# Where SP loads edge-row pairs and stores finished pairs in the third stage of a two-layer graph kernel

## Chip, cores and metric

One core of one Trainium2 chip. The metric is device time in microseconds (us) of one execution; the kernel before was run three times, and one further execution was profiled. Names: PE is TensorE (matmul), PEld its weight loads, DVE VectorE, ACT ScalarE, POOL GpSimd, SP the sync engine, which here only issues DMAs and waits.

## The reference, cut to what matters

50,000 nodes of 128 features (fp32), 25,000 edges sorted by destination, with 32 edge attributes each. Two graph layers, each followed by a residual and a layer norm. The change lies in the second layer alone:

```
i, j = src, dst                                   # of each edge
msg  = x[j] + (edge_attr @ We + be)               # 25000 x 128
agg  = segment_sum(msg, i, num_segments=50000)
h    = (1 + eps) * x + agg
out  = relu(h @ W1 + b1) @ W2 + b2
out  = layernorm(out) * gamma + beta
x    = layernorm(x + out)
```

The first layer (a relational layer: 32 relations over 8 basis matrices) makes the `x` that is read here.

## The kernel before, in words

The kernel has three stages. Stage 1 makes the first layer's messages of all edges and writes them to DRAM. Stage 2 goes over the nodes in 98 groups of 512 (4 tiles of 128), sums the messages and writes the rows `x1_rows`; meanwhile POOL scatters the edges' rows (source, destination, attributes) into `edge_rows`, ordered by source. Stage 3 is the second layer, again in 98 groups, and holds the change.

In stage 3 each engine runs its own function `stage3(k, u)` once per step i = 6k + u, in the order in which it is written. Within a step, each piece of work belongs to a group that is behind by a fixed lag: `node_group(k, u, lag)` (line 409) gives the group i - lag as `(k, u)`, as a number, and whether it exists. Nothing ties the steps of different engines together but semaphores. `each` (line 389) peels the first 18 steps and the last ones, and runs the middle in a loop of 6 steps per turn.

Two kinds of group pass through the stage. An *edge group* is 256 ordered edges. Two of them, an even and the following odd one, make a pair and share one buffer `m2_pairs[:, u // 2]` (three buffers, so a buffer is used again six steps later):

- SP, line 633, in even steps: loads the pair's edge rows (72 KB), for group i and i + 1. It first waits (line 631) until the store of the buffer's last pair has landed, `m2_stored`.
- PE, lag 2: waits for the load (`edges_loaded`), transposes the attributes (line 1416); ACT copies them (line 1588); PE multiplies by We (line 1459).
- POOL, lag 3: waits for the load, gathers `x1_rows` for the group with two indirect DMAs (line 803).
- DVE, lag 4: adds the two (line 1186) and raises `m2_summed`.
- SP, lag 5, in even steps: waits for the pair's second group (line 625), and stores the pair's messages (264 KB) to `sum_rows` (line 627).

A *node group* is 512 nodes. It is a window of edge messages for each of its four tiles and its own rows:

- SP, lag 9: in the steps in which group i - 7 is even (odd steps) it waits for the store of that pair to have landed (line 613), that is for the store that it issued one step before. Then it waits for a free slot (`sum3`), reads window starts into registers (for two groups at a time, in even steps) and issues four window loads of 66 KB each from `sum_rows` (line 584); then it waits for POOL's `xb3` and loads the 256 KB of node rows (line 458).
- DVE, lag 11: makes the 0/1 matrix that sums a window (line 1106).
- PE, lag 12: sums (lines 1447, 1449); ACT copies (line 1611); PE, lag 13: W1 (line 1437); ACT: relu (line 1594); PE, lag 14: bias and W2 (lines 1425, 1428).
- ACT, DVE and POOL, lags 14 to 16: squares (line 1577), statistics (lines 1196, 1201, 1207, 1212), scaling (line 1177), POOL's copy with beta (line 813), the sum (line 1191), root, reciprocal and shift (lines 1604, 1223, 1225), normalisation (line 1508). ACT, lag 17: output store (line 1566).

Order in SP's step before: windows and nodes (lag 9), store of a finished pair (lag 5, even steps), load of a pair of edge rows (lag 0, even steps). So in an even step the load's wait asks for the store that was issued directly ahead of it: that of the pair i - 6, i - 5, whose buffer is the one that pair i, i + 1 takes.

Of the kernel before, what the change touches and what calls it, by code (L numbers as in the profile page):

```python
# [5 lines left out]
def gnn_two_layers(  # L6
# [42 lines left out]
    P = 128  # L49
    N, D = x.shape  # L50
# [4 lines left out]
    GP = T * P  # L55
    NG = -(-N // GP)
# [13 lines left out]
    MC = D + 4  # L70
# [4 lines left out]
    M2C = D + EC  # L75
# [13 lines left out]
    U = 6  # L89
# [3 lines left out]
    edge_rows = nc.dram_tensor("edge_rows", [ET * P, EC], f32).ap()  # L93
    sum_rows = nc.dram_tensor("sum_rows", [EROWS + NT * P, MC], f32).ap()
# [4 lines left out]
    with ctx:  # L99
# [3 lines left out]
        def sem(name):  # L103
            return ctx.enter_context(nc.semaphore(name))

        def sems(name, n):
            return [sem(f"{name}{i}") for i in range(n)]
# [112 lines left out]
        m2_pairs = xg[:, :, :, :].rearrange("p s t d -> p (s t d)")[:, 0:U * 2 * M2C]\  # L220
# [47 lines left out]
        wait_passed = sem("wait_passed")  # L268
# [89 lines left out]
        edges_loaded = sems("edges_loaded", U // 2)  # L358
# [3 lines left out]
        m2_summed = sem("m2_summed")  # L362
        x1_gathered = sems("x1_gathered", U)
        m2_stored = sems("m2_stored", U // 2)
# [19 lines left out]
        def need(eng, s, value):  # L384

            if not (isinstance(value, int) and value <= 0):
                eng.wait_ge(s, value)
# [14 lines left out]
        def back(k, u, d, U=U1):  # L402

            return k + (u - d) // U, (u - d) % U

        def valid(k, u, count, U=U1):
            return not isinstance(k, int) or 0 <= U * k + u < count

        def node_group(k, u, lag):


            k, u = back(k, u, lag, U)
            return k, u, U * k + u, valid(k, u, NG, U)
# [5 lines left out]
        def last(k, u):  # L419
            return isinstance(k, int) and U * k + u == NG - 1  # L420
# [17 lines left out]
        def stored2(s):  # L438

            return 16 * (NG // 2 + s)  # L440
# [12 lines left out]
        def fours_of(rows):  # L453
            return rows.rearrange("(p j) d -> p j d", j=4)

        def load_nodes(eng, k, u, dram, done):
            for rows, tiles in rows_and_tiles(dram, xin[:, u, :, :], k, u):
                eng.dma_start(tiles, rows).then_inc(done, 16)
# [4 lines left out]
        COMPACT = NT * P  # L463
# [19 lines left out]
        def _(sp):  # L483
# [85 lines left out]
            ok = sp.value_load(ok_i[0:1, 0:1], min_val=0, max_val=1)  # L569
# [3 lines left out]
            def window_starts(n, i, groups=1):  # L573

                _, starts = nc.values_load_multi_w_load_instructions(
                    win_row[0:1, n, bass.ds(i * T, groups * T)], engines=[sp.engine],
                    min_val=0, max_val=EROWS + NT * P - P,
                    skip_runtime_bounds_check_because="prefix counts of at most E edges, or a node tile's row")
                return starts

            def load_windows(starts, win, rows, done):

                for j in range(T):
                    sp.dma_start(win[:, j, :], rows[bass.ds(starts[j], P), :]).then_inc(done, 16)
# [13 lines left out]
            ok = sp.value_load(ok_i[0:1, 1:2], min_val=0, max_val=1)  # L598
# [3 lines left out]
            held = [None]  # L602

            def stage3(k, u):
                pk, pu, p, ok = node_group(k, u, 7 + LEAD)
                if ok:
                    if isinstance(p, int) and p == 0:
                        for s in range(2):
                            sp.wait_ge(rows_stored[s], stored2(s))
                        sp.wait_ge(m2_stored[0], 16)  # L610
                    ck, cu, c, ok = node_group(k, u, 7)
                    if ok and cu % 2 == 0:
                        sp.wait_ge(m2_stored[cu // 2], 16 * (ck + 1))
                        sp.sem_inc(wait_passed, 1)
                    need(sp, sum3, p - U + 1)
                    if u % 2 == 0 or isinstance(p, int) and p == 0:
                        held[0] = window_starts(1, p, 1 if u % 2 or last(pk, pu) else 2)
                    load_windows(held[0][-T:] if u % 2 else held[0][0:T], mwin[:, pu, :, :], sum_rows,
                                 windows_loaded[pu])
                    need(sp, xb3, p - U + 1)  # L620
                    sp.sem_inc(wait_passed, 1)
                    load_nodes(sp, pk, pu, x1_rows, nodes_loaded[pu])
                ck, cu, c, ok = node_group(k, u, 5)
                if ok and cu % 2 == 1:
                    sp.wait_ge(m2_summed, c + 1)
                    sp.sem_inc(wait_passed, 1)
                    sp.dma_start(fours_of(sum_rows[bass.ds(COMPACT + (c - 1) * 2 * P, GP), :]),
                                 m2_pairs[:, cu // 2, :, 0:MC]).then_inc(m2_stored[cu // 2], 16)
                if valid(k, u, NG, U) and u % 2 == 0:
                    c = U * k + u  # L630
                    need(sp, m2_stored[u // 2], 16 * k)
                    sp.sem_inc(wait_passed, 1)
                    sp.dma_start(m2_pairs[:, u // 2, :, D:M2C], fours_of(edge_rows[bass.ds(c * 2 * P, GP), :]))\
                        .then_inc(edges_loaded[u // 2], 16)

            each(sp, NG, 2 * U, stage3, U)
            for s in range(2):
                sp.wait_ge(rows_stored[s], 2 * stored2(s))
# [998 lines left out]
```

## Time and profile before

| | us |
|---|---|
| median of 3 runs (lowest, highest) | 1756.95 (1754.22, 1758.13) |
| the profiled execution's own time | 1751.46 |
| its span, first to last instruction | 1749.6 |
| mean granted TensorE clock over the span | 0.888 |
| PE busy | 1487.2 (85%) |
| DVE busy | 1280.0 (73%) |
| POOL busy | 966.4 (55%) |
| ACT busy | 806.1 (46%) |

The span is what the trace covers; the execution's own time has some 2 us around it. A granted clock of 1.0 is TensorE at 2.4 GHz. Busy shares are means over three stages with different limits, so the rows further down are taken stage by stage. SP's DMA-issuing instructions are not counted as busy; they are seen in its timeline, engine name SPq.

### The profile page before, as it was taken

To read this page: it belongs to the slowest core of one execution; us is meant where nothing else is said; L and a number is where in the kernel's file an instruction comes from. 1 tells how busy PE (TensorE), PEld (TensorE's weight loads), DVE (VectorE), ACT (ScalarE), POOL (GpSimd) and SP (SyncE) were. 2 spreads that over 40 slices of the span, in tenths; PEclk is the share of its full clock that TensorE was granted. 3 is DMA by queue.
4 is the path that set the end of the run, shared out by engine and by line. 5 is a ranking of instruction groups with operands and counts; after the bars stand their busy time and mean duration, and the time that the engine had idled before them with its cause. 6 is when DMAs were issued, how large, how long until landed. Compare 5 with 4: busy or idle time off the path is not lost.

```text
span 1749.6 us, 38362 instructions
## 1 busy us (share of the span) xinstructions
PE 1487.2 (85%) x8088; PEld 1027.8 (59%) x8088; DVE 1280.0 (73%) x5315; ACT 806.1 (46%) x2355; POOL 966.4 (55%) x1257
## 2 busy tenths in 40 slices
PE   0289999999999999996888899678888888888885
PEld 0255555555555555555666666457677676677774
DVE  0746666776666666766999999637787787877888
ACT  0013222233322222334666666426666666666676
POOL 4026555666565565635777677555555565555642
PEclk9969888888888888988999999779899898998998
DMA  5122222233222222316999999456677676766773
GB/s 96 26 58 62 59 63 59 63 68 65 60 59 60 60 64 59 66 43 169 269 267 261 259 264 265 126 149 178 178 182 185 169 190 177 186 182 172 189 192 108
DMA packets 434737, 236.52 MB, mean 135 GB/s; under 512 B 58158, under 2 KB 420687, under 8 KB 434640
## 3 DMA queue, kind: packets, MB, share of 16 engines
q1 hardware_dynamic: 261072, 129.46, 30.9%
q10 hardware_dynamic: 154752, 76.82, 15.1%
q0 software_dynamic: 18816, 29.33, 7.3%
q14 instruction: 82, 0.67, 0.1%
q8 instruction: 15, 0.25, 0.1%
HBM read 154.03 MB, written 81.46 MB: 135 GB/s over the span
## 4 chain that ended last, share of the span: by engine, by line


## 5 line engine op out<-in xcount | busy, mean ns | idle before, releaser
L1282 PE MATMUL bank<-basis_sb,xg_t 128*128 128x512 f32 x784 | 446.3, 721 | 12.0 <-DVE msgs L944 12.0
L1477 ACT ACTIVATE seeds<-bank,coef 128x128 f32<-128x128 f32 x588 | 167.5, 366 | 382.9 <-PE bank L1282 374.4
L944 DVE SCALAR_TENSOR_TENSOR msgs<-bank,coef,msgs 128x128 f32<-128x128 f32 x784 | 216.8, 342 | 86.3 <-PE bank L1282 85.1
L1282 PEld LDWEIGHTS bank<-basis_sb,xg_t 128*128 128x128 f32 x784 | 165.1, 222 | 194.8 <-issue 159.5
L714 POOL TENSOR_TENSOR seed_sum<-seeds 128x128 f32<-128x128 f32 x196 | 124.1, 639 | 270.1 <-ACT seeds L1477 244.6
L1508 ACT ACTIVATE marks<-marks,shift,rstd 128x128 f32<-128x128 f32 x588 | 256.5, 487 | 27.8 <-DVE shift L1225 20.1
L803 POOL DMA_INDIRECT xg<-x_rows,xg x196 | 206.8, 1055 | 108.0 <-DMA xg<-edge_rows 51.3
L783 POOL DMA_INDIRECT edge_rows<-edge_now,place_now x196 | 202.5, 1033 | 91.9 <-issue 46.8
L699 POOL DMA_INDIRECT xg<-in_x,src_now x196 | 189.8, 968 | 86.5 <-issue 45.7
L813 POOL TENSOR_TENSOR seeds<-marks,beta_sb 128x512 f32<-128x512 f32 x98 | 124.5, 1270 | 186.2 <-DVE shift L1225 170.9
L1447 PEld LDWEIGHTS bank<-self_diag,marks 128*128 128x128 f32 x784 | 132.0, 199 | 53.5 <-issue 53.5
L1106 DVE SCALAR_TENSOR_TENSOR marks<-count_up,group_start,marks 128x512 f32<-128x512 f32 x196 | 144.4, 737 | 20.2 <-DMA marks<-msg_rows 12.2
L1447 PE MATMUL bank<-self_diag,marks 128*128 128x128 f32 x784 | 155.6, 281 | 0.0
L1449 PE MATMUL bank<-marks 128*128 128x128 f32 x784 | 154.9, 280 | 0.0
L1382 PE MATMUL bank<-lhs_t,loop_sb 128*128 128x512 f32 x196 | 108.0, 633 | 33.4 <-ACT lhs_t L1531 27.8
L1385 PEld LDWEIGHTS bank<-marks 128*128 128x128 f32 x784 | 103.6, 193 | 47.4 <-issue 47.4
L1196 DVE BATCH_NORM_STATS2 st<-bank 128x6 f32<-128x128 f32 x196 | 48.3, 288 | 106.4 <-ACT srcs L1577 105.5
L1449 PEld LDWEIGHTS bank<-marks 128*128 128x128 f32 x784 | 122.8, 198 | 0.0
L1428 PEld LDWEIGHTS bank<-w_sb,act_t 128*128 128x128 f32 x784 | 118.7, 217 | 5.2
L1416 PE MATMUL bank<-ident,xg 128*33 128x128 f32 x196 | 44.3, 312 | 89.6 <-DMA xg<-edge_rows 58.0
L1428 PE MATMUL bank<-w_sb,act_t 128*128 128x128 f32 x784 | 118.8, 301 | 0.0
L1437 PE MATMUL bank<-lhs_t,w_sb 128*128 128x512 f32 x196 | 113.1, 661 | 4.2 <-ACT lhs_t L1611 4.2
(178 smaller groups left out, 2775.6 us busy)
## 6 DMA issues: line engine op xcount, KB each, us to landing
marks<-msg_rows SPq DMA_DIRECT2D x392, 66.0 KB
marks<-sum_rows SPq DMA_DIRECT2D x392, 66.0 KB
marks<-in_x ACTq DMA_DIRECT2D x97, 256.0 KB
x_rows<-marks ACTq DMA_DIRECT2D x97, 256.0 KB
marks<-x_rows SPq DMA_DIRECT2D x97, 256.0 KB
out<-marks ACTq DMA_DIRECT2D x97, 256.0 KB
msg_rows<-msgs SPq DMA_DIRECT2D x49, 264.0 KB, 3.2
sum_rows<-xg SPq DMA_DIRECT2D x49, 264.0 KB, 4.3
```

The costliest lines, as they stand in the source:

```text
L699: pool.indirect_dma_start(out=xg[:, u, j, :], out_offset=None, in_=x, in_offset=bass.IndirectOffsetOnAxis(ap=src_now[:, u, j:j + 1], axis= ...
L783: pool.indirect_dma_start(out=edge_rows, out_offset=bass.IndirectOffsetOnAxis(ap=place_now[:, s, j:j + 1], axis=0), in_=edge_now[:, s, j, ...
L803: pool.indirect_dma_start(out=m2(cu)[:, j, 0:D], out_offset=None, in_=x1_rows, in_offset=bass.IndirectOffsetOnAxis(ap=m2(cu)[:, j, D + EFR ...
L813: pool.tensor_tensor(xb[:, pu % 3, :, :], xin[:, pu, :, :], beta_sb[:, :].unsqueeze(1).to_broadcast([P, T, D]), ALU.add)\
L944: dve.scalar_tensor_tensor(out=msgs[:, s, j, 0:D], in0=of[:, (b % 4) * D:(b % 4 + 1) * D], scalar=coef[:, s, j, b:b + 1], in1=seed_sum[:, ...
L1106: dve.scalar_tensor_tensor(out=hot[:, u % 3, :, :], in0=count_up[:, :].rearrange("p (t n) -> p t n", n=P), scalar=group_start[:, bass.ds(i ...
L1282: pe.matmul((second_half[w] if half else first_half[j])[:, :], xg_t[:, u % 2, j * P:(j + 1) * P], basis_sb[:, 4 * half:4 * half + 4, :], s ...
L1428: ins = pe.matmul(bank[6 + s][:, j * D:(j + 1) * D], act_t[:, s, j * P:(j + 1) * P], w2_sb[:, :], start=False, stop=(j == T - 1), skip_gro ...
L1447: pe.matmul(b[:, j * P:(j + 1) * P], xin[:, pu, j, :], self_diag[:, :], start=True, stop=False, skip_group_check=True)
L1449: ins = pe.matmul(b[:, j * P:(j + 1) * P], mwin[:, pu, j, 0:D], hot[:, pu % 3, j, :], start=False, stop=True, skip_group_check=True)
L1477: ins = act.activation(seeds[:, j, b, :], first_half[j][:, b * D:(b + 1) * D], ACT.Copy, scale=coef[:, u % 2, j, b:b + 1])
L1508: ins = act.activation(res[:, u % 2, j, :], y[:, ys, j, :], ACT.Identity, scale=rstd[:, m, 0, j:j + 1], bias=shift[:, m, 0, j:j + 1])
```

## The change

In SP's `stage3`, the store and the load of pairs are moved ahead of the windows and nodes. The store keeps its lag of 5 and stands first in even steps. The load gets a lag of 1, so that it is issued for the same pair one step later, in odd steps, and stands first there. Its wait (`m2_stored` of its buffer, the same value) is kept. All other engines' code is the same.

```diff
             def stage3(k, u):
+                ck, cu, c, ok = node_group(k, u, 5)
+                if ok and cu % 2 == 1:
+                    sp.wait_ge(m2_summed, c + 1)
+                    sp.sem_inc(wait_passed, 1)
+                    sp.dma_start(fours_of(sum_rows[bass.ds(COMPACT + (c - 1) * 2 * P, GP), :]),
+                                 m2_pairs[:, cu // 2, :, 0:MC]).then_inc(m2_stored[cu // 2], 16)
+                ck, cu, c, ok = node_group(k, u, 1)
+                if ok and cu % 2 == 0:
+                    need(sp, m2_stored[cu // 2], 16 * ck)
+                    sp.sem_inc(wait_passed, 1)
+                    sp.dma_start(m2_pairs[:, cu // 2, :, D:M2C], fours_of(edge_rows[bass.ds(c * 2 * P, GP), :]))\
+                        .then_inc(edges_loaded[cu // 2], 16)
                 pk, pu, p, ok = node_group(k, u, 7 + LEAD)
                 if ok:
...
                     need(sp, xb3, p - U + 1)
                     sp.sem_inc(wait_passed, 1)
                     load_nodes(sp, pk, pu, x1_rows, nodes_loaded[pu])
-                ck, cu, c, ok = node_group(k, u, 5)
-                if ok and cu % 2 == 1:
-                    sp.wait_ge(m2_summed, c + 1)
-                    sp.sem_inc(wait_passed, 1)
-                    sp.dma_start(fours_of(sum_rows[bass.ds(COMPACT + (c - 1) * 2 * P, GP), :]),
-                                 m2_pairs[:, cu // 2, :, 0:MC]).then_inc(m2_stored[cu // 2], 16)
-                if valid(k, u, NG, U) and u % 2 == 0:
-                    c = U * k + u
-                    need(sp, m2_stored[u // 2], 16 * k)
-                    sp.sem_inc(wait_passed, 1)
-                    sp.dma_start(m2_pairs[:, u // 2, :, D:M2C], fours_of(edge_rows[bass.ds(c * 2 * P, GP), :]))\
-                        .then_inc(edges_loaded[u // 2], 16)
```

## Rows read from the trace of the kernel before

**Rows 1.** The page's 40 slices (43.7 us each), granted clock and DMA share.
```profile
PEclk9969888888888888988999999779899898998998
DMA  5122222233222222316999999456677676766773
```

**Rows 2.** Windows: length; busy (count) of PE, PEld, DVE, ACT, POOL; PEclk; DMA share; GB/s.
```profile
60.00:760.00 700.00, 663.17 (x2963) 376.48 (x2963) 471.97 (x1762) 196.86 (x657) 382.78 (x603) 0.83 0.26 59
760.00:1100.00 340.00, 295.67 (x1818) 220.15 (x1818) 307.55 (x1361) 210.28 (x493) 224.33 (x304) 0.98 0.88 234
...
1166.60:1681.20 514.60, 440.51 (x2807) 363.99 (x2805) 402.55 (x1772) 330.28 (x1012) 288.48 (x254) 0.92 0.69 180
1681.20:1735.20 54.00, 47.82 (x315) 38.28 (x313) 52.86 (x233) 41.88 (x131) 17.48 (x14) 1.00 0.59 160
```

**Rows 3.** Groups of PE instructions by line, 1166.6 to 1681.1 us; idle time before them last.
```profile
L1416 PE MATMUL bank<-ident,xg 128*33 128x128 f32 x172 | 37.0, 299 | 76.9 <-DMA xg<-edge_rows 51.4 <-issue 25.5
L1425 PE MATMUL bank<-b_rows,ones_row 96*128 96x512 bf16 x85 | 36.3, 427 | 0.0
```

**Rows 4.** Waits of SP's queue, 1166.6 to 1681.2 us: us in total, times, longest.
```profile
SPq L632 <- DMA sum_rows<-xg: 157.9, 42, 5.0
```

**Rows 5.** Timeline of SP's queue, one pair: start us, duration us, line, transfer, count.
```profile
1305.22 0.62 SPq L627 DMA_DIRECT2D sum_rows<-xg  x1
1310.46 0.59 SPq L633 DMA_DIRECT2D xg<-edge_rows  x1
1311.40 1.90 SPq L584 DMA_DIRECT2D marks<-sum_rows  x4
1313.57 0.38 SPq L458 DMA_DIRECT2D marks<-x_rows  x1
1314.82 1.91 SPq L584 DMA_DIRECT2D marks<-sum_rows  x4
1317.00 0.38 SPq L458 DMA_DIRECT2D marks<-x_rows  x1
1317.75 0.63 SPq L627 DMA_DIRECT2D sum_rows<-xg  x1
```

**Rows 6.** Timeline of PE, starts of steps with and without a wait.
```profile
1305.02 0.38 PE L1425 MATMUL bank<-b_rows,ones_row 96*128 96x512 bf16 x1
...
1313.01 0.48 PE L1416 MATMUL bank<-ident,xg 128*33 128x128 f32 x2 [3.43 <-DMA xg<-edge_rows]
1313.28 0.63 PE L1425 MATMUL bank<-b_rows,ones_row 96*128 96x512 bf16 x1
...
1319.61 0.38 PE L1425 MATMUL bank<-b_rows,ones_row 96*128 96x512 bf16 x1
...
1483.72 0.38 PE L1425 MATMUL bank<-b_rows,ones_row 96*128 96x512 bf16 x1
...
1488.45 0.38 PE L1425 MATMUL bank<-b_rows,ones_row 96*128 96x512 bf16 x1
```

**Rows 7.** From issue to landing: line 627 (store), then line 633 (load of edge rows).
```profile
DMA to landing us min/median/max: 3.5/4.3/5.3
...
DMA to landing us min/median/max: 2.3/2.5/2.9
```

**Rows 8.** Timeline of DVE, steps that follow each other without a wait.
```profile
1484.40 1.13 DVE L1177 SCALAR_TENSOR_TENSOR marks<-bank,rstd,gamma_sb 128x128 f32<-128x128 f32 x4 [0.47 <-issue]
1485.44 0.41 DVE L1186 TENSOR_TENSOR xg<-xg,bank 128x256 f32<-128x256 f32 x1
...
1494.00 1.13 DVE L1177 SCALAR_TENSOR_TENSOR marks<-bank,rstd,gamma_sb 128x128 f32<-128x128 f32 x4
```

**Rows 9.** DMA issues, 1166 to 1681 us: gathers of line 803, median us to landing last.
```profile
xg<-x_rows,xg POOLq DMA_INDIRECT x170, 3.0
```

**Rows 10.** Timeline of PE in the fill of stage 3.
```profile
1154.79 0.61 PE L1416 MATMUL bank<-ident,xg 128*33 128x128 f32 x2 [6.08 <-issue]
...
1166.28 0.53 PE L1416 MATMUL bank<-ident,xg 128*33 128x128 f32 x2 [2.84 <-issue]
```

## Prediction

> **What bounds the kernel now.** I read the slices of the page first, for the stages: the granted clock and the DMA share change character near slice 17 and slice 25 [rows 1]. The change touches only the last stage (the third: layer 1), so I cut the span by windows [rows 2]. Its steady part runs from 1166.6 to 1681.2 us. TensorE starts one group per step there, and the reader sees 85 starts of the bias matmul of line 1425 [rows 3]: 514.6 / 85 = 6.05 us per step. No engine fills that. PE is busy 440.5 us at a granted clock of 0.92, DVE 402.6 us, which is 4.74 us per step, and the DMA engines 0.69 of the time, which is 4.2 us per step [rows 2].
>
> Next come the waits. PE sat idle 76.9 us in front of line 1416, mostly until edge rows landed [rows 3]. The waits of SP's own queue show why they are late: in front of line 632, SP waits 157.9 us, in 42 pairs, for the store of line 627 to land [rows 4]. SP's timeline has the whole cycle of a pair [rows 5]: store at 1305.22, then nothing until the load of the next pair of edge rows at 1310.46 (5.24 us), then two steps' windows and nodes, then the next store at 1317.75. From load to store is 7.29 us and holds no long wait; a pair takes 2 x 6.05 = 12.11 us on average, so from store to load is 4.82 us on average. So SP is serial and never catches up: **the third stage is bound by SP's queue, and 4.8 of its 12.1 us per pair are a wait for a store to land.** The load lands 2.5 us later [rows 7], and PE, which was ready, starts within a few tens of ns of it, at 1313.01 [rows 6].
>
> PE pays twice. Between such waits it goes from step to step in 1488.45 - 1483.72 = 4.73 us, the matmul of line 1425 taking 0.38 us. The step with the wait took 1313.28 - 1305.02 = 8.26 us and the one after 6.33 us, line 1425 taking 0.63 us at first [rows 6]: 3.4 us of wait, and then a stretch at the lower level of the clock, 1.2 GHz, behind the idle time.
>
> **The change, part by part.** No instruction is added or dropped: 49 stores, 49 loads of edge rows and their waits stay; they are moved past four window loads and the node load of a step, all on SP's own queue. No other queue's order changes.
>
> The store goes to the head of the even step i. It waits for DVE's line 1186 of step i - 1, which ends some 2.1 us after PE's line 1425 of the same step (DVE at 1485.44 + 0.41 against PE at 1483.72) [rows 6, 8]. Behind that wait stand the step's windows and nodes. Windows loaded in step i are used by DVE in step i + 2 and nodes by PE in step i + 3, so a hold of 2.1 us is covered by at least one whole step.
>
> The load goes to the odd step i + 1, first. Its wait asks for the store issued in step i. Line 613, in the same odd step, asks for the same store already, so no new dependence appears for the windows. Between store and load SP now issues, by the durations of [rows 5]: the store and the preparation of the windows 0.62 + (1.25 - 0.38) = 1.49 us, four windows 2.18 us, the nodes and preparation 0.75 us, in all **4.42 us**. That hides most of the landing (4.82 us on average): 0.4 us of wait is left. Behind the load come 0.94 + 2.17 + 0.75 = 3.86 us. SP's pair becomes 4.82 + 3.86 = **8.7 us, or 4.34 us per step**, and never under 4.42 + 3.86 = 8.28 us. What was 12.1 us per pair is below what DVE and PE need, so SP stops being the bound.
>
> Is the edge load, a step later in SP's order, then late? With steps of 4.85 us, store 2.1 us after line 1425 of step i - 1, load 4.8 us after it, landed 2.5 us after that [rows 7]: 9.4 us. PE wants it for line 1416 of step i + 2, 0.2 us ahead of 3 x 4.85 = 14.6 us. It now arrives with PE waiting; it will have about 4.9 us to spare. Even queued behind a full node load (256 KB at the 180 GB/s of [rows 2] is 1.5 us) it is in time. POOL's gathers, one step behind PE, take 3.0 us to land [rows 9] and DVE sums a step later still; they have the same spare time.
>
> What is late next: DVE. Its own steps without a wait take (1494.00 - 1484.40) / 2 = 4.80 us from one line 1177 to the next [rows 8], against 4.73 for PE; its mean busy time is 4.74. PE's steps will follow DVE's. I take **4.85 us per step**: 4.80 from these rows and 0.05 for pairs in which SP or a gather still comes late. Bounds: 4.73 (PE's, a slight underestimate of DVE's) and 5.05 (one store landing in three late by 1 us beyond its 1.0 us of slack, or POOL's gathers slowing DVE). DMA: 4.2 us per step of transfer time is 0.87 of 4.85; the second stage ran at 0.88 over its whole length and at 9 tenths or more in its middle slices [rows 1, 2], so it fits, without much room.
>
> The sum: 85 x 4.85 = 412.3 us instead of 514.6, **102.3 us less**. The fill before 1166.6 has two waits of PE for edge rows, 6.08 and 2.84 us [rows 10]. They go in the same way; between nothing and 8.9 us I take 6, as some of it returns as waits for SP's windows. The drain behind 1681.2 (68.4 us), in which nearly all loads are done, and the stages ahead are untouched: 0. Together 108 us. Against the profiled execution's 1751.46 us (span 1749.6 and 1.9 around it) this gives 1643; the median of the runs shown, 1756.95, is 5.5 above that execution, so for a median I forecast **1647 us**. What this measurement can tell from no change is about 0.2%, 3.5 us.
>
> **Rival A, SP stays the bound because the store lands later.** The same bytes in less time load the DMA engines 0.87 instead of 0.69, and the store's landing, 3.5 to 5.3 us [rows 7], may stretch. Beyond L = 9.7 - 3.86 = 5.8 us it sets the pace. At L = 6.5 us a pair takes 10.4 us, a step 5.2: 85 x 5.2 = 442, 73 us saved, 5 in the fill, 1679 us. For it: the longest landings, 5.3 us, are near the limit. Against: the store is now issued behind one node load, as before, and the mean is a full 1 us below the limit. The Trainium skill (DMA: Bandwidth & Descriptors, Queues, rings and completion order) has a completion's semaphore land only after every earlier write of the same DMA engine, across its queues; by that rule output stores and gathers in flight count too, and a busier queue would bring this case. Chance 0.15.
>
> **Rival B, the clock.** In the first stage PE is busy 663 of 700 us and is granted only 0.83 [rows 2], without long idle times. If the third stage without its waits fell to that, a step would take 4.73 / 0.83 = 5.70 us, 485 us in all: 30 us saved and 6 in the fill, 1721 us. Against: in the tail, 54 us with PE busy 0.89 of the time, the clock is 1.00 [rows 2]. The Trainium skill (TensorE: Matmul & The Clock Gate, What's actually happening) holds that the lower clock is the idle default and activity lifts it; by that rule alone the step is the 4.85 us of my sum, and the first stage's row does not fit it plainly, which is why this case keeps a chance. 0.06.
>
> **Rival C, nothing gained.** If the hand-over from store to load were itself what the end waits for, however SP fills the time, the wait would only move: 1757 us. The slack worked out above (4.9 us for the load) speaks against it. Chance 0.02.
>
> **Rival D, slower.** The store's landing at the head of an odd step holds windows, nodes and edge rows together. If it takes more than 12.11 - 3.86 = 8.2 us, SP's pair is longer than now; at 8.8 us it is 12.7 us, 6.33 per step, 538 in all, 24 us more: 1781 us. No landing above 5.3 us is in the trace [rows 7]. Chance 0.02.
>
> **The numbers.** My forecast has 0.75; its own range is 1631 (4.73 us per step, 8.9 in the fill: 515 - 402 + 9 = 121 less, and a few us of scatter) to 1667 (5.05 us per step: 85 us and 3). Adding most of rival A, up to L = 6.8, gives 1631 to 1690. Rival B's end, C and D are outside. Faster by over 0.2%: A, B and mine, 0.96. Same: 0.02. Slower: 0.02.
>
> **What would show it.** In the profile after: SP's wait for the store shrinks from 3.8 us per pair to under 1 us, and SP then waits for DVE's line 1186 instead; from store to load about 4.4 to 5 us in SP's timeline, from store to store 9.7; PE's wait for edge rows at line 1416 gone; line 1425 starts every 4.8 to 4.9 us; granted clock in the stage near 1.0; DMA share about 0.86; DVE busy above 0.95 and the first two stages as before. The forecast is wrong if store to store stays near SP's own sum with long landings (A), if the clock stays below 0.9 with PE busy (B), or if PE still waits for edge rows (the slack was misjudged).

## The result, and the profile after

The changed kernel takes 1648.8 us in the median of 4 runs (1644.96 to 1654.64), the kernel before 1757.5 (1754.22 to 1758.4): a ratio of 0.939, 95% interval 0.935 to 0.942. The forecast was 1647 us, 1631 to 1690. Ratios, here and below, leave disturbed executions out, so one need not be the quotient of the medians beside it.

Windows of the changed kernel's trace, cut at the same places as before (start of the bias matmul of step 14, of step 99, and of the last step); columns as in [rows 2]:

```profile
1163.16:1574.11 410.95, 408.03 (x2808) 340.55 (x2806) 396.41 (x1769) 318.47 (x1011) 290.49 (x253) 1.00 0.88 226
1574.11:1628.70 54.59, 47.90 (x314) 38.28 (x312) 53.42 (x236) 42.28 (x133) 17.58 (x15) 1.00 0.55 147
1628.70:1643.10 14.40, 2.23 (x9) 1.85 (x9) 8.39 (x43) 6.35 (x19) 1.26 (x1) 0.50 0.21 67
```

The 85 steps take 410.95 us instead of 514.6 [rows 2]: 4.835 us per step instead of 6.05, and 103.7 of the span's 106.5 us. The first two stages (1114.3 us to the first load of edge rows, 1116.0 before) and the drain (69.0 us, 68.4 before) are as they were; the fill went from 50.6 to 48.9 us. PE is busy 99% of the steady part at a granted clock of 1.00, DVE 96%, the DMA engines are at 0.88 instead of 0.69.

SP's queue in the changed kernel: first its timeline over one pair (against [rows 5]; the store is line 609 now, the load line 615), then its waits from 1155 to 1575 us (against [rows 4]):

```profile
1353.48 0.63 SPq L609 DMA_DIRECT2D sum_rows<-xg  x1
1355.25 1.89 SPq L584 DMA_DIRECT2D marks<-sum_rows  x4
1357.41 0.39 SPq L458 DMA_DIRECT2D marks<-x_rows  x1
1358.17 0.59 SPq L615 DMA_DIRECT2D xg<-edge_rows  x1
1359.12 1.89 SPq L584 DMA_DIRECT2D marks<-sum_rows  x4
1361.29 0.38 SPq L458 DMA_DIRECT2D marks<-x_rows  x1
1363.70 0.63 SPq L609 DMA_DIRECT2D sum_rows<-xg  x1
```
```profile
SPq L608 <- DVE xg L1186: 49.3, 41, 2.4
SPq L614 <- DMA sum_rows<-xg: 1.6, 3, 0.8
```

From store to load hardly any gap waits for a landing any more: 4.69 us here, 4.53 on average, nearly all issue. The waits for the store to land fell from 157.9 us to 1.6. What SP waits for is the last gap, 1361.67 to 1363.70: DVE's line 1186, ahead of the next store. SP now runs ahead and is held back by DVE.

PE's timeline, starts of steps in the changed kernel (against [rows 6]), and DVE's (against [rows 8]):

```profile
1350.97 0.38 PE L1425 MATMUL bank<-b_rows,ones_row 96*128 96x512 bf16 x1
...
1355.70 0.38 PE L1425 MATMUL bank<-b_rows,ones_row 96*128 96x512 bf16 x1
...
1360.43 0.38 PE L1425 MATMUL bank<-b_rows,ones_row 96*128 96x512 bf16 x1
1365.40 0.41 PE L1416 MATMUL bank<-ident,xg 128*33 128x128 f32 x2
1365.65 0.38 PE L1425 MATMUL bank<-b_rows,ones_row 96*128 96x512 bf16 x1
1370.48 0.38 PE L1425 MATMUL bank<-b_rows,ones_row 96*128 96x512 bf16 x1
```
```profile
1351.76 1.12 DVE L1177 SCALAR_TENSOR_TENSOR marks<-bank,rstd,gamma_sb 128x128 f32<-128x128 f32 x4
1357.14 1.13 DVE L1177 SCALAR_TENSOR_TENSOR marks<-bank,rstd,gamma_sb 128x128 f32<-128x128 f32 x4 [0.44 <-issue]
1361.98 1.13 DVE L1177 SCALAR_TENSOR_TENSOR marks<-bank,rstd,gamma_sb 128x128 f32<-128x128 f32 x4
1366.73 1.13 DVE L1177 SCALAR_TENSOR_TENSOR marks<-bank,rstd,gamma_sb 128x128 f32<-128x128 f32 x4
```

No wait for edge rows stands before line 1416, and line 1425 takes 0.38 us everywhere. PE's steps have a period of six: three of 4.73 us, one of 5.2, two of 4.83 (the lines above show four of the six). DVE's step is long once in six (5.38 us, with 0.44 us marked "issue" ahead of line 1177), the length of one turn of its loop of six steps; its other steps take 4.68 to 4.84 us. The delay reaches PE through ACT, whose queue waits for DVE's line 1212 before it makes the copy (line 1611) that PE's line 1437 needs:

```profile
1361.03 0.30 ACT L1604 ACTIVATE sd<-mv,ln_eps 128x8 f32<-128x8 f32 x1 [0.97 <-DVE mv L1212]
1361.23 0.58 ACT L1611 ACTIVATE lhs_t<-bank 128x512 f32<-128x512 f32 x1
1361.95 1.10 PE L1437 MATMUL bank<-lhs_t,w_sb 128*128 128x512 f32 x2 [0.25 <-ACT lhs_t L1611]
```

Issues and landings in the changed kernel, 1163 to 1574 us (against [rows 7]):

```profile
sum_rows<-xg SPq DMA_DIRECT2D x42, 264.0 KB, 3.9
xg<-edge_rows SPq DMA_DIRECT2D x42, 72.0 KB, 3.2
```

The store lands in 3.9 us (median) instead of 4.3, the load in 3.2 instead of 2.5.

### The profile page after: what moved, and what is told of

The parts are those of the page before. It is cut to its first block, busy times and chain, and to the rows that moved or that the text cites. A ratio compares the mean times of both kernels' runs of the same rounds, so it can differ in the third digit from the quotient of the medians.

```text
span 1643.1 us, 38362 instructions
## 1 busy us (share of the span) xinstructions
PE 1460.9 (89%) x8088; PEld 1008.8 (61%) x8088; DVE 1275.7 (78%) x5315; ACT 793.3 (48%) x2355; POOL 970.0 (59%) x1257
## 4 chain that ended last, share of the span: by engine, by line
## 5 line engine op out<-in xcount | busy, mean ns | idle before, releaser
L803 POOL DMA_INDIRECT xg<-x_rows,xg x196 | 210.7, 1075 | 65.2 <-issue 48.7
L1447 PEld LDWEIGHTS bank<-self_diag,marks 128*128 128x128 f32 x784 | 128.0, 194 | 46.9 <-issue 46.9
L1177 DVE SCALAR_TENSOR_TENSOR marks<-bank,rstd,gamma_sb 128x128 f32<-128x128 f32 x392 | 110.4, 345 | 5.6 <-issue 5.4
L1437 PE MATMUL bank<-lhs_t,w_sb 128*128 128x512 f32 x196 | 104.8, 616 | 7.6 <-ACT lhs_t L1611 7.6
L1531 ACT ACTIVATE lhs_t<-bank 128x512 f32<-128x512 f32 x98 | 58.5, 597 | 105.0 <-PE bank L1385 51.1
L1428 PEld LDWEIGHTS bank<-w_sb,act_t 128*128 128x128 f32 x784 | 104.0, 193 | 3.8
L1428 PE MATMUL bank<-w_sb,act_t 128*128 128x128 f32 x784 | 104.2, 276 | 0.0
```

Of the source, the lines that this page charges most:

```text
L803: pool.indirect_dma_start(out=m2(cu)[:, j, 0:D], out_offset=None, in_=x1_rows, in_offset=bass.IndirectOffsetOnAxis(ap=m2(cu)[:, j, D + EFR ...
L1428: ins = pe.matmul(bank[6 + s][:, j * D:(j + 1) * D], act_t[:, s, j * P:(j + 1) * P], w2_sb[:, :], start=False, stop=(j == T - 1), skip_gro ...
L1447: pe.matmul(b[:, j * P:(j + 1) * P], xin[:, pu, j, :], self_diag[:, :], start=True, stop=False, skip_group_check=True)
```

## The experiments

In what follows theory S is that of the prediction: the third stage was bound by SP's serial queue, and the gain is the landing of the store that other issues now hide. The table gives the time per step of the steady part beside the whole times, since the first two stages, whose code is the same in every kernel here, differ by up to 25 us between executions: step 14 begins at 1147.7 us in e2's profile and at 1172.4 us in e9's. The steady part is the mean over the 85 steps from 14 to 99 in each run's trace, so those stages are not in it; "store to load" and "load to store" are means on SP's queue in that part.

| kernel | us, median | us per step | store to load | load to store | clock of the stage |
|---|---|---|---|---|---|
| before | 1757.5 | 6.05 | 4.67 | 7.47 | 0.92 |
| changed | 1648.8 | 4.84 | 4.53 | 5.14 | 1.00 |
| e1 load moved only | 1738.4 | 5.86 | 7.20 | 4.53 | 0.93 |
| e2 store moved only | 1634.5 | 4.84 | 4.51 | 5.14 | 1.00 |
| e3 store in the middle | 1705.9 | 5.51 | 4.09 | 6.92 | 0.97 |
| e4 load last | 1650.1 | 4.85 | 7.42 | 2.30 | 1.00 |
| e5 load two steps late | 1912.7 | 7.91 | 4.55 | 11.33 | 0.82 |
| e6 before, nine matmuls more | 1807.4 | 6.69 | 4.16 | 9.03 | 1.00 |
| e7 changed, three squared | 1631.8 | 4.73 | 4.49 | 4.89 | 1.00 |
| e8 changed, two issues more | 1645.3 | 4.87 | 4.63 | 5.11 | 1.00 |
| e9 before, five matmuls more | 1743.6 | 5.91 | 4.26 | 7.52 | 1.00 |
| e10 changed, five issues more | 1711.0 | 5.57 | 4.61 | 6.55 | 0.96 |
| e11 before, three squared | 1743.0 | 5.93 | 4.30 | 7.56 | 0.93 |
| e12 changed again | 1647.9 | 4.83 | 4.51 | 5.12 | 1.00 |

Beside e1 to e4 the kernel before took 1746.7 us, beside e5 to e8 1744.6, beside e9 to e12 1746.3. The clock is that of the window 1200 to 1550 us. The extra issues of e8 and e10 lie between load and store.

**e1: the load alone is moved.**

```diff
@@ in SP's stage3, at the end of the step, behind the store @@
+                ck, cu, c, ok = node_group(k, u, 1)
+                if ok and cu % 2 == 0:
+                    need(sp, m2_stored[cu // 2], 16 * ck)
...
-                if valid(k, u, NG, U) and u % 2 == 0:
```

> Only the load is moved (lag 1, at the end of the odd step); the store stays behind windows and nodes. Theory S (SP's serial order: what counts is how much SP issues between a store and the next wait for it): line 613 at the head of the odd step now asks for the store that was issued directly ahead of it, so the 4.8 us of waiting only move from the load to line 613. SP's pair stays 12.1 us, the time 1757 us, within 10 us; SP's waits near 3.7 us per pair, at line 613. Rival theory L (the gain came from taking the load out of the even step, so that its wait stands a step behind the store): most of the gain, about 1650 to 1670 us.

It took 1738.4 us (the kernel before beside it 1746.7), a ratio to the kernel before of 1.004 (0.999 to 1.010). SP's waits in its steady part:

```profile
SPq L614 <- DMA sum_rows<-xg: 145.0, 43, 4.0
```

The wait is for the same store and has nearly the same sum as in [rows 4]; it stands a little later in the queue's order, in front of the windows of the odd step instead of the load. Theory S holds and theory L falls. The pair is 11.7 us, not 12.1, since SP waited 3.4 us on average where it had waited 3.8; that, and a series in which the kernel before too was 11 us faster, put the time under the 1747 to 1767 us expected.

**e2: the store alone is moved.**

```diff
             def stage3(k, u):
+                ck, cu, c, ok = node_group(k, u, 5)
+                if ok and cu % 2 == 1:
+                    sp.wait_ge(m2_summed, c + 1)
...
                     load_nodes(sp, pk, pu, x1_rows, nodes_loaded[pu])
-                ck, cu, c, ok = node_group(k, u, 5)
-                if ok and cu % 2 == 1:
...
                 if valid(k, u, NG, U) and u % 2 == 0:
```

> Only the store is moved to the head of the even step; the load stays at lag 0 at the end of the even step. On SP's queue this gives the order store, windows, nodes, load, windows, nodes, the same as the whole change has. Theory S: all of the gain, 1649 us, within 5 us. Theory L: little or no gain, 1700 to 1757 us.

Ratio 0.939 (0.931 to 0.947), 4.84 us per step and 4.51 + 5.14 us on SP's queue: the whole gain. Its time is 1634.5 us, under the 1644 to 1654 expected, because its first two stages happened to be shorter (step 14 begins at 1147.7 us, at 1163.2 in the changed kernel's profile). On SP's queue the edit gives the same order as the full change: at the end of an even step or at the head of the next odd one is the same place. Before: windows, nodes, **store, load**, windows, nodes. After: **store**, windows, nodes, **load**, windows, nodes. The diff moves two things, the queue sees one.

**e3: the store between windows and nodes.**

```diff
                     load_windows(held[0][-T:] if u % 2 else held[0][0:T], mwin[:, pu, :, :], sum_rows,
                                  windows_loaded[pu])
+                ck, cu, c, ok = node_group(k, u, 5)
+                if ok and cu % 2 == 1:
+                    sp.wait_ge(m2_summed, c + 1)
...
+                pk, pu, p, ok = node_group(k, u, 7 + LEAD)
+                if ok:
                     need(sp, xb3, p - U + 1)
...
-                ck, cu, c, ok = node_group(k, u, 5)
-                if ok and cu % 2 == 1:
...
```

> The store stands between the windows and the nodes of the even step, the load at the end of the even step as before. Theory S: only the node load (0.38 us and 0.37 of preparation) hides some of the landing; from load to store about 6.6 us, from store to load 4.5 to 4.8, a pair 11.1 to 11.4 us, a step 5.6 to 5.7: about 30 to 40 us less than before, 1717 to 1727 us. A rival by which any DMA between store and load frees the queue: 1649 us.

Ratio 0.979 (0.972 to 0.986), 5.51 us per step. SP's timeline in it, store at line 624, load at line 635, and its waits in the steady part:

```profile
1309.11 0.63 SPq L624 DMA_DIRECT2D sum_rows<-xg  x1
1310.01 0.40 SPq L458 DMA_DIRECT2D marks<-x_rows  x1
1312.76 0.61 SPq L635 DMA_DIRECT2D xg<-edge_rows  x1
```
```profile
SPq L634 <- DMA sum_rows<-xg: 105.3, 42, 3.3
```

One node load between store and load takes the wait from 3.8 to 2.5 us per pair, and the step lies between the two ends. The gain goes by how much is issued in between, not by whether anything is. The step is 0.1 to 0.2 us shorter than expected, and the time is under the 1717 to 1727 us expected: from store to load it is 4.09 us on average, not 4.5 to 4.8, while load to store is 6.92 and not 6.6. That the 4.09 comes from the nodes, which are no longer in the queue ahead of the store, is not shown: with the nodes ahead it is 4.67 in the first profile, but 4.16 to 4.30 in e6, e9 and e11.

**e4: the load at the end of the odd step.** The lines are those of the change, with the load's five lines behind the nodes instead of ahead of the windows.

> Store first in the even step as in the change, the load at the end of the odd step, so 3.9 us later than in the change. Tests the slack of the edge rows, which I put at 4.9 us. Theory S with that slack: the rows come 1 us ahead of PE's need; 1649 us, at most 8 more; PE's wait at line 1416 stays under 10 us in all. If the slack is in truth under 3 us, PE waits at every pair: 1 us or more per pair and the lower clock behind it, 1690 us or more.

1650.1 us, ratio 0.946 (0.939 to 0.952); 4.85 us per step. PE's line 1416 in it, 1166.5 to 1578 us:

```profile
L1416 PE MATMUL bank<-ident,xg 128*33 128x128 f32 x170 | 33.9, 281 | 5.1 <-issue 2.4 <-DMA xg<-edge_rows 2.2
```

5.1 us of idle time in all: the slack is just used up. In the changed kernel's own rows: issued at 1358.17, landed 3.2 us later at 1361.4, wanted by line 1416 at 1365.40. That is 4.0 us to spare. e4 takes some 3.7 of it: the load is issued 2.9 us later behind the store (7.42 against 4.53) and lands in 4.0 us instead of 3.2 (medians of the steady parts).

**e5: the load one whole pair late**, at the end of the next even step. Its lines stand where e4 has them, with a lag of 2:

```diff
-                ck, cu, c, ok = node_group(k, u, 1)
+                ck, cu, c, ok = node_group(k, u, 2)
```

> The load at lag 2, at the end of the next even step: a whole pair (9.7 us) later than in the change, so some 5 us past its slack. Theory S: PE waits for edge rows at every pair, and store, load and PE form one loop: store 2.1 us behind PE's step start, 4.4 us of issue to the load, 2.5 to 3.2 us of landing, and two steps of PE, the first at the lower clock (6.3 us): 15 to 16 us per pair, 7.5 to 8 us per step, 1880 to 1930 us, slower than the kernel before. If PE gets the rows in time all the same, 1649 us.

1912.7 us, 7.91 us per step, 15.8 us per pair, as worked out. Its steps of PE:

```profile
1304.07 0.38 PE L1425 MATMUL bank<-b_rows,ones_row 96*128 96x512 bf16 x1
1312.56 0.61 PE L1416 MATMUL bank<-ident,xg 128*33 128x128 f32 x2 [3.94 <-DMA xg<-edge_rows]
1312.96 0.63 PE L1425 MATMUL bank<-b_rows,ones_row 96*128 96x512 bf16 x1
...
1318.89 0.38 PE L1425 MATMUL bank<-b_rows,ones_row 96*128 96x512 bf16 x1
```

The picture is that of [rows 6], but the cause is another. Here SP waits 7.4 us per pair (308.9 us, 42 times) for DVE's line 1186, and not for a landing: PE, DVE, store and load have become one loop. The same wait in front of line 1416 is a symptom in both kernels; which engine is the bound is read from what SP waits for. It is also the measured price of putting the load too late, some 264 us.

**e6 and e9: the clock.** The kernel before, with matmuls whose results nobody reads, ahead of PE's wait. They keep PE busy through the wait, so that its clock does not fall; nine of them in e6 (shown), five in e9.

```diff
                     need(pe, ea3_copied, p - 1)
+                    f, filled = node_group(k, u, 14)[2:]
+                    if filled and pu % 2 == 0:
+                        pe.wait_ge(act3, f + 1)
+                        for _ in range(9):
+                            pe.matmul(bank[3][:, 0:2 * D], ident[:, :], basis_sb[:, 0:2, :], start=True, stop=True)
                     pe.wait_ge(edges_loaded[pu // 2], 16 * (pk + 1))
```

> The kernel before with nine extra matmuls (128x256, about 2.4 us) ahead of PE's wait for edge rows in each pair's first step, results unused. It takes away PE's idle time, and so the lower clock, but no wait of SP. Theory S (SP sets the pace, PE's clock does not): no change, 1757 us within 8 us, with the granted clock of the stage near 1.0. Rival K (part of the gain is the clock that comes back, 1.6 us per pair): 1690 to 1700 us.

e6 missed. Steps with the nine took 8.70 us, so the nine cost 8.70 - 4.73 = 3.97 us and not 2.4; PE's pair was 13.4 us and PE the bound: 1807 us. It says nothing on the clock. e9 has five:

> The kernel before with five extra matmuls (128x256) per pair instead of nine. Nine took 3.97 us and made PE the bound (13.43 us per pair); five take about 2.2 us, so PE's pair is 9.46 + 2.2 = 11.7 us, under SP's 12.1. Theory S: steps of 14 to 99 stay at 6.0 to 6.1 us each, with the granted clock of the stage clearly above 0.92 and the wait for edge rows under 1 us per pair. Rival K (the lower clock is part of the price): 5.3 us per step, the 1.6 us of slow matmuls per pair being saved.

Windows of e9's steady part, columns as in [rows 2], and SP's waits in it:

```profile
1172.41:1674.64 502.23, 498.14 (x3228) 416.06 (x3225) 401.69 (x1772) 327.37 (x1012) 289.25 (x254) 1.00 0.69 186
```
```profile
SPq L632 <- DMA sum_rows<-xg: 141.1, 42, 4.1
```

The clock is 1.00 instead of 0.92 and PE's idle time is gone, yet a step takes 5.91 us, a little under the 6.0 to 6.1 expected and far from rival K's 5.3. The 0.15 us that it is under 6.05 is SP's: from store to load 4.26 us instead of 4.67, while load to store is nearly unchanged (7.52 against 7.47). The kernel before was not profiled on this chip; e11, run there with no extra matmul and a clock of 0.93, takes 5.93 us, 0.02 more. So the lower clock before cost nothing that shows here: its time lay inside SP's. Rival K falls.

**e7 and e11: what bounds the changed kernel.** One of four tiles' statistics goes from DVE to ACT.

```diff
-    SQUARED = 2
+    SQUARED = 3
```

> The changed kernel with one more of four tiles squared on ACT (3 instead of 2), so one bn_stats and one bn_aggr less per step on DVE (about 0.28 us) and one activation more on ACT (0.47 us). Theory D (DVE sets the pace after the change, with 4.83 us per step): PE's 4.73 us and its loop turn set it, 4.75 to 4.80 us per step, 3 to 8 us less, 1641 to 1646 us. If PE, or SP and its transfers, bound it: no change, 1649 us. If ACT becomes the bound: slower.

1631.8 us; the steady part of e7:

```profile
1164.90:1567.00 402.10, 402.10 (x2807) 337.60 (x2805) 377.51 (x1602) 344.46 (x1182) 292.74 (x254) 1.00 0.89 232
```

PE is busy 402.10 of 402.10 us, a step takes 4.73 us, and the period of six is gone. DVE, its loop turn included, was what kept the changed kernel above PE's own pace; the turn is there in e7 too, but DVE now has time for it:

```profile
1326.37 1.13 DVE L1177 SCALAR_TENSOR_TENSOR marks<-bank,rstd,gamma_sb 128x128 f32<-128x128 f32 x4 [0.47 <-issue]
```

That saves 0.1 us per step, 9 us in the steady part, a little over the 3 to 8 expected.

> The kernel before with three of four tiles squared on ACT. In the changed kernel this took a step from 4.84 to 4.73 us. Before, SP sets the pace and DVE is idle a fifth of the time, so theory S has no change: 6.0 to 6.1 us per step. If DVE's chain was part of the pace before, 5.9 us or less.

e11: 5.93 us per step, between the 6.0 to 6.1 of theory S and the 5.9 or less of its rival. All of its shortening is from store to load again (4.30, load to store 7.56), and e9, with DVE as before, has the same step. Its whole-time ratio to the kernel before came out as 1.012 (1.006 to 1.019), though its median (1743.0) is under that of before beside it (1746.3). The first stages scatter by up to 25 us, so I read no difference out of whole times here and go by the steady part. What frees DVE is worth nothing that shows while SP is the bound.

**e8 and e10: how near SP's queue is to the bound again.** Small loads of 16 KB that nobody reads, issued behind the nodes of odd steps: two in e8, five in e10.

```diff
+                ck, cu, c, ok = node_group(k, u, 1)
+                if ok and cu % 2 == 0:
...
+                    for n in range(2):
+                        sp.dma_start(spare[:, n, :], msg_rows[EROWS - P:EROWS, 0:32]).then_inc(extra_done, 16)
```

> The changed kernel with two extra small loads (128x32, unused) on SP's queue per pair, about 0.9 to 1.0 us of issue. SP waits 1.2 us per pair for DVE now (49.3 us in 41 pairs), so it can take them: 1649 us, at most 5 more, and SP's wait for DVE falls to under 0.5 us per pair. If SP is still the bound in some pairs, 42 x 0.5 us or more: 1670 us.

> The changed kernel with five extra small loads per pair on SP instead of two. With two, SP had no wait for DVE left and a pair took 9.74 us. If SP's queue is a plain sum of issues and one landing, five make it the bound again: 9.7 + 3 x 0.55 = 11.3 us per pair, 5.6 to 5.7 us per step between steps 14 and 99, 65 to 75 us more than the change. If the extra issues were hidden by something else, 4.85 us per step.

e8: 1645.3 us, 4.87 us per step, and no wait of SP for DVE left. e10: 1711.0 us, ratio 0.982 (0.975 to 0.988), 5.57 us per step; that is just under the 5.6 to 5.7 expected, and 62 us above the change where 65 to 75 were expected. Over e10's 85 steps the trace has no wait of SP at all. SP's timeline in e10, one way from nodes to store and the next from load to store, then in e8; extra loads at line 642, store at line 611:

```profile
1302.86 0.38 SPq L460 DMA_DIRECT2D marks<-x_rows  x1
1303.45 2.25 SPq L642 DMA_DIRECT2D spare<-msg_rows  x5
1306.07 0.62 SPq L611 DMA_DIRECT2D sum_rows<-xg  x1
...
1310.52 0.59 SPq L617 DMA_DIRECT2D xg<-edge_rows  x1
...
1317.48 0.62 SPq L611 DMA_DIRECT2D sum_rows<-xg  x1
```
```profile
1306.70 0.38 SPq L460 DMA_DIRECT2D marks<-x_rows  x1
1307.29 0.83 SPq L642 DMA_DIRECT2D spare<-msg_rows  x2
1308.49 0.62 SPq L611 DMA_DIRECT2D sum_rows<-xg  x1
```

From nodes to store is 3.21 us here and 0.75 in [rows 5], so five issues cost 2.46 us; a pair takes 4.61 + 6.55 = 11.16, and 11.16 - 2.46 = 8.7 us is SP's queue without them. In e8 the two cost 1.79 - 0.75 = 1.04 us and 9.74 - 1.04 = 8.7 us again. So the queue is a plain sum of its issues, as theory S has it. The changed kernel, at 9.67 us per pair, has 1.0 us to spare.

The 8.7 us is a mean over three unlike pairs. In nearly every turn of e10's loop the way from load to store is 6.3 to 6.5 us in two of three pairs and 6.9 to 7.0 in the third (here 1310.52 to 1317.48), and the way from store to load is 4.4 or 4.5 us in two and 4.9 to 5.0 in one. Three pairs are one turn of SP's loop of six steps; that the turn is what adds the time is argued from this period, not shown.

> The changed kernel once more, as a measure of how far executions differ and on the same chip as the three above: 4.83 to 4.86 us per step between steps 14 and 99, and a ratio to the kernel before of 0.935 to 0.945.

e12: ratio 0.943 (0.938 to 0.949), 4.83 us per step. The steady part repeats to within 0.01 us per step.

## Why the prediction was right, point by point

- **The bound.** SP's serial queue bound the stage: shown by e1, e2 and e3, which differ only in what SP issues between a store and the next wait for it, and by e10, in which issues alone bring SP back as the bound.
- **SP's new pair.** 8.7 us was forecast, and e8 and e10 give 8.7, but partly by luck, as two terms were off in opposite directions. I had left 0.4 us of waiting for the landing. There was next to none (1.6 us in all), as the landing was 3.9 us in the median and not the 4.8 from store to load that I took; the mean from store to load before was 4.67 us. And the issues alone take 8.7 us, not 8.28: the pair of [rows 5] is one of the shorter two of three. In the trace of before, load to store takes 7.3 to 7.4 us in two pairs and some 7.75 in the third, 7.47 on average; I had read 7.29.
- **The step.** 4.85 us was forecast and 4.835 measured, 102.3 against 103.7 us for the stage. DVE was rightly named as next, but the two terms of the figure were not what they were taken for. 4.80 us is not DVE's own pace, as it does most steps in 4.68 to 4.77 and PE keeps its own 4.73 in three steps of six; and the allowance of 0.05 us was for late transfers. What lies between 4.73 and 4.835 is the long step at the turn of DVE's loop, 5.38 us once in six steps, 0.44 us of it marked "issue". I had the row for it, "0.47 <-issue" at 1484.40 in [rows 8], and took it for an exception. That the sum came so near is partly luck.
- **The load "a step later".** This step of the working missed. On SP's queue the load keeps its place, and only the store passes windows and nodes (e2). The arrival that I worked out was right in kind, as it started from the store; its slack is 4.0 us and not 4.9, mostly because the load now lands in 3.2 us behind a node load. The text had allowed up to 1.5 us for that.
- **The fill.** 6 us was forecast; 1.7 in the first profile, and 4.2 in e12. The size was off; it is 2 to 4 us.
- **The whole time.** 1647 us was forecast and 1648.8 measured. That it is within 2 us is luck too: e2, with the same order on SP's queue, took 1634.5 us, since the first two stages scatter more than that.
- **PE pays twice.** True of PE's timeline, not of the time: e9 shows that the clock's part was free. The sum did not count it, but the sentence reads as if it did.
- **Rival A** (longer landings) did not come. The DMA share rose from 0.69 to 0.88, and the store landed no later: medians of 3.6 to 4.1 us in the changed kernel and e2, e4, e7, e8 and e12, of 3.8 to 4.4 us with the old order in before, e6, e9 and e11 (1200 to 1550 us of each trace). The rule of the Trainium skill (DMA: Bandwidth & Descriptors, Queues, rings and completion order), that a completion lands after every earlier write of its DMA engine, would fit the load's landing, which is longer with transfers issued ahead of it: 2.5 us before, 3.5 right behind the nodes in e1, 4.0 behind windows and nodes in e4. No run here shows that the rule is the cause, and the larger traffic of the changed kernel did not lengthen the store's landing.
- **Rival B** (the clock at 0.83 with PE always busy) fell: 1.00 over 411 us at 99% busy. That is what the Trainium skill (TensorE: Matmul & The Clock Gate, What's actually happening) would have; the first stage's 0.83, in the changed kernel too, is not explained by these runs and was not tried.
- **Rivals C and D** fell with the result; e5 shows that a slower outcome was there to be had, not through the landing but through a load put too late.

## What to carry to other kernels

On an in-order queue, look for a transfer directly followed by a wait for its landing, and put independent issues between the two; what counts is their sum of issue times against the landing, not where in the step the lines stand. Write out the queue's cyclic order before and after a diff: here two moves in the code were one on the queue. Take the price of a step from a whole turn of the loop, not from one pair. And before counting an engine's idle time or its lower clock as part of the price, find which queue sets the period, since everything inside that period is free, and fixing it gains nothing (e9, e11).

## What the runs showed of the hardware

- A DMA issue on SP costs 0.38 to 0.63 us of the queue, whatever its size: 0.38 for 256 KB of nodes, 2.25 for five loads of 16 KB. Twelve issues per pair and what lies between them make the queue's floor of 8.7 us (e8, e10).
- The 72 KB load lands in 2.5 us when SP issued it after waiting for the store's landing (before), and in 3.5 us right behind a 256 KB node load (e1), at nearly the same DMA share (0.69 and 0.72).
- Once per turn of its loop of six steps DVE stands still for 0.44 to 0.47 us before line 1177, in the changed kernel, in before and in e7 alike. It costs time where DVE has none to spare: one PE step of 5.2 us in six in the changed kernel, all steps at 4.73 us in e7.
- The first stage keeps a granted clock of 0.82 to 0.85 (60 to 760 us of the 14 profiles) with PE 95% to 96% busy. The profiles with 0.84 or 0.85 reach step 14 at 1147.7 to 1158.2 us, those with 0.82 or 0.83 at 1163.2 to 1172.4 us, so the scatter of the first two stages goes with that clock; what sets it is not shown.
